# h, x_self and ten split tiles in PSUM, sixteen low parts on GpSimd: a change to a CIN tower

## The chip, the cores and the metric

The kernel runs on one core of one Trainium2 chip. The metric is the device time of one execution, in microseconds (us). It uses TensorE (PE, matmuls), VectorE (DVE), ScalarE (ACT), GpSimd (POOL), and SyncE (SP), which only issues DMAs. In this kernel TensorE writes its results to PSUM, whose banks are used as tensors of 128 partitions x 512 f32.

## The reference

39 embedding tables give e of shape 1024 x 39 x 16 (batch, field, dim). A compressed interaction network of three layers follows, then a small MLP:

```python
for i, (W, b) in enumerate(zip(Ws, bs)):
    z = jnp.einsum('bfd,bgd->bfgd', x, h)
    cur = jax.nn.relu(jnp.einsum('bfgd,fgl->bld', z, Wr) + b[None, :, None])
    if i != n - 1:
        h, direct = cur[:, :L // 2], cur[:, L // 2:]
    else:
        direct = cur
    outs.append(direct)
return jnp.concatenate(outs, axis=1).sum(-1)
...
h = relu(concat([z, dense_ctx]) @ W_top1 + b_top1)
y = relu(h @ W_top2 + b_top2) @ W_top3
```

The 128 maps of each layer are 64 that feed the next one and 64 that are summed over dim (all 128 in the last layer). Everything is f32.

## The kernel before

The 16384 columns (batch x dim) are worked in 32 chunks of 512 columns. The contraction over pairs (f, g) is cut into tiles of up to 128 pairs: 7 tiles in layer 0, where symmetric pairs are merged (117 rows), 20 in layer 1 and 20 in layer 2. For a tile VectorE forms the product z = x * h (`product`), and TensorE multiplies z by 128 columns of weights and adds into the layer's PSUM bank (`contract`).

Tiles go in jobs of two (one of one). A *native* job (N) takes z as f32 on TensorE; each tile shows as two matmul records. A *split* job (S) takes three fp32r matmuls instead: ScalarE copies z to z_hi (`split_hi`), VectorE subtracts z_lo = z - z_hi (`split_lo`), and TensorE adds w_hi z_hi + w_lo z_hi + w_hi z_lo. `GROUPS` says which job is which; before, 31 of the 47 tiles of a chunk are native and 16 are split.

In a chunk c each engine runs its own list in order: jobs1 (layer 1 of chunk c), jobs0 (layer 0 of chunk c+1), jobs2 (layer 2 of chunk c). Products of jobs2 need h of layer 1: ScalarE reads the finished bank with `relu_h` (the straight form, two activations) and `relu_h_turned` (the same rows in the other order, four activations), and in the same way jobs1 of the next chunk need h of layer 0. Layer 1 and layer 2 use the first ("straight") half of h for their first five jobs, the turned half for the last five. jobs0 thus stands between the end of jobs1 and the first product that needs h of layer 1. The rings of z are four deep, and an engine waits on semaphores that carry counts (z_made, hi_made, lo_made, z_used).

GpSimd gathers the embeddings of chunk c+3 (ten indirect DMAs, each with 128 rows of 16 f32, into one buffer `emb`) and sums the 512 columns of r01 and r2 over dim with four adds each (`sum_dims`, in `fold`). VectorE transposes `emb` in blocks (`transpose_x`), SyncE stores the result to `x_rows` in DRAM with 12 DMAs (`store_x`), and loads it back replicated as x_shift, x_self and x_quad (`load_shift`, `load_quad`). After the last chunk TensorE and ScalarE run the MLP.

## Time and profile before

| | |
|---|---|
| median of 3 runs | 1355.21 us (1354.37 to 1355.66) |
| profiled execution, its own time | 1354.55 us |
| its span, first to last instruction | 1352.7 us |
| PE busy | 1274.2 us (94%) |
| DVE busy | 1233.7 us (91%) |
| POOL busy | 731.1 us (54%) |
| ACT busy | 611.0 us (45%) |
| DMA share of its 16 engines, hardware queue | 54.5% |
| granted TensorE clock, mean | 0.999 |

The span is what the trace covers; the execution's own time is 1.85 us longer. Busy time counts an engine while an instruction of it runs; matmul records overlap, so that PE's share is an upper reading. The name in front of the arrow in a row is what the instruction writes, those behind it what it reads.

### The profile page before, as it was taken

The page shows a single profiled execution, that of the slowest core. Times are in us where ns is not written, and L with a number is a line of the kernel's source. Part 1 is how long each engine was busy: PE and PEld are TensorE (multiplying, and loading weights), DVE is VectorE, ACT ScalarE, POOL GpSimd, SP SyncE. Part 2 cuts the span into 40 slices and gives each one's busy share as a digit, 9 for nine tenths or more (in the row PEclk, how much of TensorE's full clock was granted, in tenths as well). Part 3 has the DMA queues.
Part 4 walks back from the last instruction along what each step waited for, and adds up shares of the span by engine and source line. Part 5 has one row for each costly group of instructions (what it writes and reads, how often), then busy time and mean ns, then how long its engine had stood idle before and what let it go on. Part 6 is the DMA issues. An engine that isn't in the chain of part 4 may idle for free.

```text
span 1352.7 us, 15351 instructions
## 1 busy us (share of the span) xinstructions
PE 1274.2 (94%) x3608; PEld 675.4 (50%) x3608; DVE 1233.7 (91%) x1066; ACT 611.0 (45%) x759; POOL 731.1 (54%) x613
## 2 busy tenths in 40 slices
...
GB/s 131 158 165 113 123 126 139 140 129 110 108 111 105 138 140 124 110 108 111 114 136 139 140 119 111 85 111 136 138 140 122 109 111 109 116 138 137 33 0 1
DMA packets 70283, 156.73 MB, mean 116 GB/s; under 512 B 47404, under 2 KB 58156, under 8 KB 62423
## 3 DMA queue, kind: packets, MB, share of 16 engines
q1 hardware_dynamic: 60022, 153.86, 54.5%
...
## 4 chain that ended last, share of the span: by engine, by line
PE 50%; DVE 21%; issue 15%; ACT 9%; POOL 3%; DMA 2%; DVEq 0%; ACTq 0%; POOLq 0%; SPq 0%
PE ps_layer L614 47%; DVE z L526 18%; ACT h L426 6%; DVE z_lo L534 3%; PE ps_m L634 3%; ACT z_hi L412 3%; POOL emb L357 2%; DMA emb<-table,rows_now 2%; POOL fold L374 0%; DMA bases_sb<-bases 0%; POOL fold L369 0%; ACT w_hi L402 0%; ACT z L446 0%; DVEq L524 0%; DVEq L522 0%
## 5 line engine op out<-in xcount | busy, mean ns | idle before, releaser
L614 PE MATMUL ps_layer<-z,w_all 128*128 128x512 f32 (+1 forms) x1984 | 898.1, 594 | 54.3 <-DVE z L526 54.3
L526 DVE TENSOR_TENSOR z<-x_quad,h 128x1024 f32<-128x1024 f32 x640 | 775.6, 1259 | 11.5 <-ACT h L419 6.1
L614 PEld LDWEIGHTS ps_layer<-z,w_all 128*128 128x128 f32 (+1 forms) x1984 | 377.1, 190 | 431.7 <-issue 389.5
L412 ACT ACTIVATE z_hi<-z 128x1024 fp32r<-128x1024 f32 (+1 forms) x256 | 270.8, 1058 | 651.6 <-DVE z L526 624.6
L357 POOL DMA_INDIRECT emb<-table,rows_now x320 | 427.8, 1337 | 137.9 <-issue 111.8
L534 DVE TENSOR_TENSOR z_lo<-z,z_hi 128x1024 fp32r<-128x1024 f32 (+1 forms) x256 | 331.3, 1294 | 8.2 <-ACT z_hi L412 8.1
L614 PE MATMUL ps_layer<-z_hi,w_hi 128*128 128x512 f32 (+1 forms) x512 | 279.8, 546 | 19.6 <-DVE z_lo L534 18.0
L369 POOL TENSOR_TENSOR fold<-r 128x256 f32<-128x256 f32 x64 | 78.1, 1221 | 379.3 <-ACT r L472 345.0
L614 PE MATMUL ps_layer<-z_lo,w_hi 128*128 128x512 f32 (+1 forms) x512 | 203.1, 397 | 0.0
L614 PE MATMUL ps_layer<-z_hi,w_lo 128*128 128x512 f32 (+1 forms) x512 | 202.3, 395 | 0.0
L426 ACT ACTIVATE h<-ps_layer,bias 32x512 f32<-32x512 f32 x256 | 173.9, 679 | 4.0
L526 DVE TENSOR_TENSOR z<-x_shift,x_self 117x1024 f32<-117x1024 f32 (+1 forms) x128 | 145.6, 1176 | 24.6 <-DMA x_shift<-x_rows 21.9
L614 PEld LDWEIGHTS ps_layer<-z_hi,w_hi 128*128 128x128 f32 (+1 forms) x512 | 96.5, 188 | 139.9 <-DVE z_lo L534 119.2
L374 POOL TENSOR_TENSOR fold<-fold 128x128 f32<-128x128 f32 (+1 forms) x128 | 142.9, 1116 | 22.8 <-POOL fold L374 11.4
L614 PEld LDWEIGHTS ps_layer<-z_hi,w_lo 128*128 128x128 f32 (+1 forms) x512 | 97.2, 190 | 50.5 <-issue 35.8
L614 PEld LDWEIGHTS ps_layer<-z_lo,w_hi 128*128 128x128 f32 (+1 forms) x512 | 96.0, 188 | 22.5
L378 POOL TENSOR_TENSOR sum<-fold 128x32 f32 (+1 forms) x64 | 59.1, 923 | 15.8 <-POOL fold L374 15.8
L418 ACT ACTIVATE h<-ps_layer,bias 64x512 f32<-64x512 f32 x64 | 43.8, 685 | 25.6 <-PE ps_layer L614 24.8
L419 ACT ACTIVATE h<-ps_layer,bias 64x512 f32<-64x512 f32 x64 | 43.7, 682 | 0.8
L353 POOL COPY rows_now<-rows_all 128x10 int32 (+1 forms) x32 | 22.2, 694 | 31.8 <-DVE x_t L563 20.4
L563 DVE STREAM_TRANSPOSE x_t<-emb 128x160 f32<-128x160 f32 x32 | 10.8, 338 | 23.9 <-DMA emb<-table,rows_now 23.9
L438 ACT ACTIVATE r<-ps_layer,bias 128x512 f32<-128x512 f32 x32 | 22.0, 687 | 10.7 <-PE ps_layer L614 7.1
...
## 6 DMA issues: line engine op xcount, KB each, us to landing
x_quad<-x_rows SPq DMA_DIRECT2D x128, 640.0 KB, 13.7
...
x_rows<-x_t SPq DMA_DIRECT2D x32, 8.0 KB, 1.4
```

The lines of the kernel that those rows point to most:

```text
L357: nc.gpsimd.indirect_dma_start(out=emb[:, m * D:(m + 1) * D], out_offset=None, in_=table, in_offset=bass.IndirectOffsetOnAxis(ap=rows_now[ ...
L369: nc.gpsimd.tensor_tensor(fold[:, 0:n], r[:, 0:n], r[:, n:2 * n], ALU.add).then_inc(used, 1)
L374: nc.gpsimd.tensor_tensor(fold[:, at + 2 * n:at + 3 * n], fold[:, at:at + n], fold[:, at + n:at + 2 * n], ALU.add).then_inc(folded, 1)
L378: nc.gpsimd.tensor_tensor(total[:, bass.ds(c * BC, BC)], fold[:, at:at + BC], fold[:, at + BC:at + 2 * BC], ALU.add).then_inc(folded, 1)
L412: nc.scalar.activation(z_hi[k][0:job.parts, 0:job.n, :], z[kind][k][0:job.parts, 0:job.n, :], ACT.Copy).then_inc(hi_made, 1)
L418: nc.scalar.activation(h[0:H, 0, :], ps[layer][0:H, :], ACT.Relu, bias=bias[layer][0:H, :])
L419: nc.scalar.activation(h[H:P, 0, :], ps[layer][0:H, :], ACT.Relu, bias=bias[layer][0:H, :]).then_inc(h_made[layer], 1)
L426: relu = nc.scalar.activation(h[k * R:(k + 1) * R, 1, :], ps[layer][g, :], ACT.Relu, bias=bias[layer][g, :])
L526: nc.vector.tensor_tensor(z[job.kind][k][0:rows, 0:job.n, :], x, h.rearrange("p (o n) -> p o n", o=1).broadcast_to([rows, job.n, CH]), ALU ...
L534: nc.vector.tensor_tensor(z_lo[k][0:rows, 0:job.n, :], z[SPLIT][k][0:rows, 0:job.n, :], z_hi[k][0:rows, 0:job.n, :].bitcast(F32), ALU.subt ...
L614: mm = nc.tensor.matmul(ps[bank][:], w[0:rows, at + t, :], v[0:rows, t, :], start=j is jobs[0] and t == 0 and p == 0, stop=j is jobs[-1] a ...
L634: mm = nc.tensor.matmul(ps_m[n % 4][0:w.shape[-1], :], w, v, start=first and k == 0, stop=last and k == len(terms) - 1)
```

## The change

GpSimd's work: it no longer sums over dim; instead it computes z_lo of eight jobs (16 tiles) a chunk. These are a new kind (Q in `GROUPS`, PSPLIT in the code), with z in `z_pool` in SBUF. The gathers of a chunk are spread between these subtractions in runs of 1, 1, 6, 1 and 1. The five S jobs (10 tiles, DSPLIT) keep z_lo on VectorE, but their z lies in PSUM (`z_ps`, one buffer of two banks). So 26 of 47 tiles are split and 21 are native.

PSUM: h is held in two banks (`h_straight`, `h_turned`) that layers 1 and 2 share, where h1 and h2 were two SBUF tensors; x_self is copied to a bank `self_ps` by ScalarE (`copy_self`). The four banks `ps_m` of the MLP are gone; it borrows self_ps, ps[0] and the two of h (`top_bank`).

VectorE: no transpose; the columns are now ordered batch by dim, so that `emb` (now two buffers) is stored straight from the gather by SyncE (6 DMAs a chunk, runs of 16 f32 where they were 32). The sums over dim are one `tensor_reduce` of 512 columns each, placed before the last-but-one job of jobs1 (r2 of the chunk before) and of jobs2 (r01).

TensorE: a split job now multiplies the z_hi of both tiles first and waits for z_lo only then.

```diff
-GROUPS = {0: "N2 S2 N2 N1",
-          1: "N2 S2 N2 N2 S2" + " N2 N2 S2 N2 N2",
-          2: "N2 S2 N2 N2 S2" + " N2 S2 N2 S2 N2"}
+GROUPS = {0: "N2 S2 N2 N1",
+          1: "N2 Q2 N2 S2 Q2" + " N2 Q2 S2 N2 Q2",
+          2: "N2 N2 Q2 S2 Q2" + " N2 Q2 S2 N2 Q2"}
-EARLY = 1
-RING = (4, 4)
+EARLY = 3
+RING = (4, 2, 4)
...
-        h1, h2 = sb("h1", [P, 2, CH]), sb("h2", [P, 2, CH])
-        ps_m = [pb(f"ps_m{i}") for i in range(4)]
+        h = [pb("h_straight"), pb("h_turned")]
+        z_ps = ctx.enter_context(nc.psum_tensor("z_ps", [P, 2, CH], F32))
+        self_ps = pb("self_ps")
+        ps_m = [self_ps, ps[0], h[0], h[1]]
...
+            def split_lo(job, c, q):
+
+                wait_apart(pool, hi_made[PSPLIT], count(job, c))
+                nc.gpsimd.tensor_tensor(part(z_lo, job, c, q), z_of(job, c, q), part(z_hi, job, c, q).bitcast(F32),
+                                        ALU.subtract).then_inc(lo_made[PSPLIT], 1)
...
-                    sum_dims(0, sum01, r01, r01_made, r01_used, c)
-                    if not (last and q + 3 >= QS):
-                        gather(c + 3)
-                    sum_dims(1, sum2, r2, r2_made, r2_used, c)
+                    split_lo(lo1[0], c, q)
+                    if more:
+                        gather_rows(c + 3, q + 3)
+                        gather(q + 3, 0, 1)
+                    split_lo(lo1[1], c, q)
+                    split_lo(lo1[2], c, q)
+                    if more:
+                        gather(q + 3, 1, 2)
+                    split_lo(lo1[3], c, q)
+                    if more:
+                        gather(q + 3, 2, 8)
+                    split_lo(lo2[0], c, q)
+                    split_lo(lo2[1], c, q)
+                    split_lo(lo2[2], c, q)
+                    if more:
+                        gather(q + 3, 8, 9)
+                    split_lo(lo2[3], c, q)
+                    if more:
+                        gather(q + 3, 9, GATHERS)
...
+            def copy_self(chunk):
+
+                act.wait_ge(x_self_in, 2 * SPT * 16 * (chunk + 1))
+                nc.scalar.activation(self_ps[0:P0], x_self[0:P0], ACT.Copy).then_inc(self_made, 1)
...
                     if not end:
+                        act.wait_ge(z_made[jobs2[-1].kind], count(jobs2[-1], c))
+                        relu_h_turned(0)
                         for j in early:
                             split_hi(j, c + 1, q + 1)
                     relu2(c)
...
+            def sum_dims(total, r, made, made_before, used, c):
+
+                dve.wait_ge(made, made_before)
+                nc.vector.tensor_reduce(total[:, bass.ds(c * BC, BC)], r[:].rearrange("p (b d) -> p b d", d=D),
+                                        mybir.AxisListType.X, ALU.add).then_inc(used, 1)
...
-            transpose_x(0)
-            transpose_x(1)
...
                     if j.split:
-                        pe.wait_ge(lo_made, n + RING[j.kind])
-                        s = s_at[j.layer, j.t0]
-                        passes = ((w_hi, s, z_hi[k]), (w_lo, s, z_hi[k]), (w_hi, s, z_lo[k]))
+                        s, hi, lo = s_at[j.layer, j.t0], z_hi[j.kind][k], z_lo[j.kind][k]
+                        pe.wait_ge(hi_made[j.kind], n)
+                        for t in range(j.n):
+                            tile(w_hi, s, hi, t, first=True)
+                            tile(w_lo, s, hi, t)
+                        pe.wait_ge(lo_made[j.kind], n + (RING[PSPLIT] if j.kind == PSPLIT else 1))
+                        for t in range(j.n):
+                            mm = tile(w_hi, s, lo, t, last=True)
```

GpSimd, in the middle of a chunk, before: the last add of the first sum, then the ten gathers, then the second sum.

```order
L378 ISA [waits folded]
L378 TENSOR_TENSOR sum01<-fold 128x32
L228 REGISTER_ALU
L228 REGISTER_ALU [waits folded]
L353 ISA [waits t_made]
L353 COPY rows_now<-rows_all 128x10
L228 REGISTER_ALU
L357 DMA emb<-table,rows_now 128x16 [waits rows_copied]
L357 DMA emb<-table,rows_now 128x16 x9
L369 TENSOR_TENSOR fold<-r2 128x256 [waits r2_made]
```

GpSimd now, from behind the first subtraction of a chunk to the run of six gathers: four subtractions a layer stand between the gathers, each behind a wait for ScalarE's z_hi (hi_made2 is that of kind Q).

```order
L363 ISA [waits x_stored]
L363 COPY rows_now1<-rows_all 128x10
L226 REGISTER_ALU
L369 DMA emb1<-table,rows_now1 128x16 [waits rows_copied]
L226 REGISTER_ALU
L381 TENSOR_TENSOR z_lo2_1<-z_pool1,z_hi2_1 128x1024 [waits hi_made2]
L226 REGISTER_ALU
L381 TENSOR_TENSOR z_lo2_2<-z_pool2,z_hi2_2 128x1024 [waits hi_made2]
L369 DMA emb1<-table,rows_now1 128x16
L226 REGISTER_ALU
L381 TENSOR_TENSOR z_lo2_3<-z_pool3,z_hi2_3 128x1024 [waits hi_made2]
L369 DMA emb1<-table,rows_now1 128x16 x6
```

Between `rows_now` and the last gather of a chunk there were no other instructions; now eight subtractions of a chunk's worth are among them, and the run of six gathers stands ahead of the first subtraction of layer 2.

ScalarE, at the end of jobs2, before (z1_k is a z buffer of a split job, z_hi its copy; h1 is h of layer 0).

```order
L418 ACTIVATE h1<-ps_layer0,bias0 64x512 [waits z_used0]
L419 ACTIVATE h1<-ps_layer0,bias0 64x512
L409 REGISTER_ALU
L412 ACTIVATE z_hi3<-z1_3 128x1024 [waits z_used1,z_made1]
L426 ACTIVATE h1<-ps_layer0,bias0 32x512 x4
L409 REGISTER_ALU
L412 ACTIVATE z_hi0<-z1_0 128x1024 [waits z_used1,z_made1]
L409 ISA
L412 ACTIVATE z_hi1<-z1_1 128x1024 [waits z_used1,z_made1]
L224 REGISTER_ALU
L438 ACTIVATE r2<-ps_layer2,bias2 128x512 [waits r2_used,z_used0]
```

ScalarE now, at the same place (z_hi2_k belongs to Q jobs, z_hi1_k to S jobs).

```order
L431 ACTIVATE z_hi1_1<-z_ps 128x1024 [waits z_used1,z_made1]
L431 ACTIVATE z_hi2_3<-z_pool3 128x1024 [waits z_used2,z_made2]
L449 ACTIVATE h_turned<-ps_layer0,bias0 32x512 [waits z_made2]
L449 ACTIVATE h_turned<-ps_layer0,bias0 32x512 x3
L429 ISA
L431 ACTIVATE z_hi2_0<-z_pool0 128x1024 [waits z_used2,z_made2]
L429 ISA
L431 ACTIVATE z_hi1_0<-z_ps 128x1024 [waits z_used1,z_made1]
L429 REGISTER_ALU
L431 ACTIVATE z_hi2_1<-z_pool1 128x1024 [waits z_used2,z_made2]
L222 REGISTER_ALU
L461 ACTIVATE r2<-ps_layer2,bias2 128x512 [waits r2_used,z_used2]
```

The four activations of the turned h of layer 0 stood between splits of jobs2, before the last split of it; now they stand behind the last split of jobs2 and wait for its product, and three splits of the next chunk come behind them.

VectorE, at the start of jobs1 of a chunk, before.

```order
L524 ISA [waits x_quad_in1,h1_made]
L526 TENSOR_TENSOR z0_3<-x_quad1,h1 128x1024 [waits z_used0]
L522 ISA
L526 TENSOR_TENSOR z1_1<-x_quad1,h1 128x1024 [waits lo_made]
L524 REGISTER_ALU
L526 TENSOR_TENSOR z0_0<-x_quad1,h1 128x1024 [waits z_used0]
L534 TENSOR_TENSOR z_lo1<-z1_1,z_hi1 128x1024 [waits hi_made]
L524 REGISTER_ALU
L526 TENSOR_TENSOR z0_1<-x_quad1,h1 128x1024 [waits z_used0]
L522 REGISTER_ALU
L526 TENSOR_TENSOR z1_2<-x_quad1,h1 128x1024 [waits lo_made]
```

VectorE now, at the same place.

```order
L550 ISA [waits x_quad_in1,h1_made]
L555 TENSOR_TENSOR z_nat2<-x_quad1,h_straight 128x1024 [waits z_used0]
L552 ISA
L555 TENSOR_TENSOR z_pool0<-x_quad1,h_straight 128x1024 [waits lo_made2]
L550 REGISTER_ALU
L555 TENSOR_TENSOR z_nat3<-x_quad1,h_straight 128x1024 [waits z_used0]
L554 ISA
L555 TENSOR_TENSOR z_ps<-x_quad1,h_straight 128x1024 [waits lo_made1]
L552 REGISTER_ALU
L555 TENSOR_TENSOR z_pool1<-x_quad1,h_straight 128x1024 [waits lo_made2]
L562 TENSOR_TENSOR z_lo1_0<-z_ps,z_hi1_0 128x1024 [waits hi_made1]
```

The products read h from a bank, the second and the fifth go to `z_pool` and only the fourth has its subtraction on this engine; the subtraction stands again one product behind.

## Rows read from the trace of the kernel before

**Rows 1.** Groups of instructions, shapes apart: the products of VectorE; columns: xcount | busy, mean | idle.

```profile
L526 DVE TENSOR_TENSOR z<-x_quad,h 128x1024 f32<-128x1024 f32 x640 | 775.6, 1259 | 11.5 <-ACT h L419 6.1 <-DMA x_quad<-x_rows 4.4 <-PE ps_layer L614 1.0
```

**Rows 2.** Timeline of ScalarE (start, us): the relu L438 that ends each chunk.

```profile
102.47 0.69 ACT L438 ACTIVATE r<-ps_layer,bias 128x512 f32<-128x512 f32 x1
...
610.97 0.69 ACT L438 ACTIVATE r<-ps_layer,bias 128x512 f32<-128x512 f32 x1
...
649.72 0.69 ACT L438 ACTIVATE r<-ps_layer,bias 128x512 f32<-128x512 f32 x1
...
1274.08 0.69 ACT L438 ACTIVATE r<-ps_layer,bias 128x512 f32<-128x512 f32 x1
```

**Rows 3.** Timeline of VectorE in one chunk.

```profile
645.02 1.23 DVE L534 TENSOR_TENSOR z_lo<-z,z_hi 128x1024 fp32r<-128x1024 f32 x1 [0.26 <-ACT z_hi L412]
646.16 3.49 DVE L526 TENSOR_TENSOR z<-x_quad,h 128x1024 f32<-128x1024 f32 x3
649.64 1.25 DVE L534 TENSOR_TENSOR z_lo<-z,z_hi 128x1024 fp32r<-128x1024 f32 x1
...
660.12 1.75 DVE L526 TENSOR_TENSOR z<-x_quad,h 128x1024 f32<-128x1024 f32 x1
661.79 3.93 DVE L526 TENSOR_TENSOR z<-x_shift,x_self 117x1024 f32<-117x1024 f32 x3
```

**Rows 4.** Timeline of TensorE: split, then native tiles.

```profile
617.55 0.39 PE L614 MATMUL ps_layer<-z_hi,w_lo 128*128 128x512 f32 x1
...
618.71 3.60 PE L614 MATMUL ps_layer<-z,w_all 128*128 128x512 f32 x8
...
622.38 0.39 PE L614 MATMUL ps_layer<-z_hi,w_lo 128*128 128x512 f32 x1
```

**Rows 5.** Timeline of GpSimd, beside a working VectorE, then beside an idle one.

```profile
650.89 1.96 POOL L357 DMA_INDIRECT emb<-table,rows_now  x1 [0.30 <-issue]
...
662.36 1.08 POOL L374 TENSOR_TENSOR fold<-fold 128x64 f32<-128x64 f32 x1 [0.18 <-POOL fold L374]
...
433.28 0.73 POOL L369 TENSOR_TENSOR fold<-r 128x256 f32<-128x256 f32 x1
...
434.82 0.32 POOL L374 TENSOR_TENSOR fold<-fold 128x64 f32<-128x64 f32 x1 [0.18 <-POOL fold L374]
```

**Rows 6.** Groups of GpSimd, from 0 to 415 and from 0 to 850 us.

```profile
L357 POOL DMA_INDIRECT emb<-table,rows_now x113 | 144.9, 1282 | 40.7 <-issue 30.8 <-POOL rows_now L353 9.9
...
L357 POOL DMA_INDIRECT emb<-table,rows_now x226 | 299.4, 1325 | 93.2 <-issue 74.5 <-POOL rows_now L353 18.8
```

**Rows 7.** Timeline: the two long gaps of GpSimd.

```profile
422.74 0.99 POOL L357 DMA_INDIRECT emb<-table,rows_now  x1 [12.88 <-issue]
...
858.39 0.94 POOL L357 DMA_INDIRECT emb<-table,rows_now  x1 [11.78 <-issue]
```

**Rows 8.** Groups of ScalarE instructions, shapes apart.

```profile
L412 ACT ACTIVATE z_hi<-z 128x1024 fp32r<-128x1024 f32 x224 | 236.9, 1058 | 453.5 <-DVE z L526 450.4
...
L418 ACT ACTIVATE h<-ps_layer,bias 64x512 f32<-64x512 f32 x64 | 43.8, 685 | 25.6 <-PE ps_layer L614 24.8
...
L402 ACT ACTIVATE w_hi<-w_all 128x256 fp32r<-128x256 f32 x7 | 2.3, 402 | 11.9 <-DMA w_all<-w 11.9
...
L500 ACT ACTIVATE x_shift<-ps_m 1x512 f32<-1x512 f32 x2 | 1.2, 587 | 3.9 <-PE ps_m L634 3.9
```

**Rows 9.** Timeline of the start: a gather behind its copy, SyncE's stores, TensorE's first products.

```profile
23.95 0.19 POOL L353 COPY rows_now<-rows_all 128x10 int32<-128x10 int32 x1 [5.78 <-DVE x_t L563]
24.95 0.96 POOL L357 DMA_INDIRECT emb<-table,rows_now  x1 [0.81 <-POOL rows_now L353]
...
23.88 5.51 SPq L276 DMA_DIRECT2D x_rows<-x_t  x12
30.49 0.33 SPq L282 DMA_DIRECT2D x_self<-x_rows  x1
...
59.58 3.63 PE L614 MATMUL ps_layer<-z,w_all 128*128 128x512 f32 x4 [3.67 <-DVE z L526]
```

More of the change, by code:

```diff
@@ L65, in layer_jobs @@
     for g in GROUPS[layer].split():
-        jobs.append(Job(layer, t, int(g[1]), "NS".index(g[0])))
+        jobs.append(Job(layer, t, int(g[1]), KINDS.index(g[0])))
         t += jobs[-1].n
@@ L438, in relu2 @@
                 nc.scalar.activation(r2[:], ps[2][:], ACT.Relu, bias=bias[2][:]).then_inc(r2_made, 1)
-            last_split = [j for j in jobs2 if j.split][-1]
-            assert last_split.t0 >= M1 // P
             def relu_top(n, to, bias_m, m):
                 act.wait_ge(ps_m_made, n + 1)
-                nc.scalar.activation(to, ps_m[n % 4][:], ACT.Relu, bias=bias_m[:, m:m + 1]).then_inc(ps_m_read, 1)
-            early = [j for j in jobs1 if j.split][:EARLY]
-            splits2 = [j for j in jobs2 if j.split]
+                nc.scalar.activation(to, top_bank(n)[:], ACT.Relu, bias=bias_m[:, m:m + 1]).then_inc(ps_m_read, 1)
+            splits1, splits0, splits2 = [[j for j in jobs if j.split] for jobs in (jobs1, jobs0, jobs2)]
+            early = splits1[:EARLY]
+            half2 = jobs2[len(jobs2) // 2 - 1]
+            assert half2.tx + half2.n == TX and not half2.turned
+            copy_self(0)
             for j in first_jobs:
-                split_hi(j, None, 0)
-            relu_h(0, h1, first_jobs[-1], None)
-            relu_h_turned(0, h1)
+                if j.split:
+                    split_hi(j, None, 0)
+            relu_h(0, first_jobs[-1], None)
+            relu_h_turned(0)
             for j in early:
@@ L538, in layer @@
-            def layer(jobs, c, q, h, wait_for):
-                pending = []
-                for g, j in enumerate(jobs):
-                    wait_for(j)
-                    x = x_shift[0:P0, j.t0:j.t0 + j.n, :] if j.layer == 0 else x_tiles(j, q)
-                    product(j, c, q, x, h if j.layer == 0 else h[:, j.turned, :])
-                    if j.kind == SPLIT:
-                        pending.append((g, j))
-                    if pending and pending[0][0] <= g - LAG:
-                        split_lo(pending.pop(0)[1], c, q)
-                for _, j in pending:
-                    split_lo(j, c, q)
+                dve.wait_ge(hi_made[DSPLIT], count(job, c))
@@ new lines, in split_lo, with layer @@
+                nc.vector.tensor_tensor(part(z_lo, job, c, q), z_of(job, c, q), part(z_hi, job, c, q).bitcast(F32),
+                                        ALU.subtract).then_inc(lo_made[DSPLIT], 1)
+            def layer(jobs, c, q, wait_for, late=lambda: None):
+                pending = None
+                for j in jobs:
+                    wait_for(j)
+                    if j is jobs[-2]:
+                        late()
+                    assert not (pending and j.kind == DSPLIT)
+                    if j.layer == 0:
+                        product(j, c, q, x_shift[0:P0, j.t0:j.t0 + j.n, :], self_ps[0:P0])
+                    else:
+                        product(j, c, q, x_tiles(j, q), h[j.turned][:])
+                    if pending:
+                        split_lo(pending, c, q)
+                    pending = j if j.kind == DSPLIT else None
+                assert not pending
```

268 lines of the change are left out of this document (130 added, 138 removed).

## The prediction

> **What bounds the kernel now.** I read the busy shares first (PE 94%, DVE 91%), and they do not decide. Then the timelines. Steady chunks are 649.72 - 610.97 = 38.75 us apart, 38.76 with rounding [rows 2]; over the 30 chunks between the first and the last relu of that group there are 1171.6 us, 8.8 more than 30 x 38.76, which two disturbed chunks take (below).
>
> TensorE: a pass of a split tile takes (618.71 - 617.55) / 5 = 0.232 us. The eight native records take until a pass before 622.38, so 3.44 / 8 = 0.43 each, 0.86 a native tile against 0.696 a split one [rows 4]. A chunk is 31 x 0.86 + 16 x 0.696 = 37.8 us: TensorE idles 1.0 us of each.
>
> VectorE: a full product or subtraction starts 1.14 us behind the one in front; a subtraction that waited for z_hi takes some 0.06 more ahead of it (three products and the next start: 3.48) [rows 3]. But where GpSimd adds, one product takes 1.75, and three 3.93 instead of 3.49: 0.95 us for one sum, 1.9 for the two of a chunk. The sum is 23 x 1.14 + 0.6 (the half job) + 8 x 1.20 + 0.3 (transpose) + 1.9 + 0.3 (the wait of 0.26 in [rows 3]) = 38.9 us. That is the chunk. In all 640 products it idled 11.5 us [rows 1]. VectorE sets the pace, and TensorE is 1 us behind it. So moving work off VectorE pays at first in full, and after 1 us only what TensorE gives too.
>
> **GpSimd's price.** Beside an idle VectorE an add of 256 takes 0.73 and one of 64 takes 0.32; beside a working one the 64 take 1.08 [rows 5]. So 0.41 / 192 = 2.14 ns an element, and 1024 elements are 0.73 + 768 x 0.00214 = 2.4 us, if VectorE does not hold it up. A gather takes 0.96 alone and 1.96 under VectorE [rows 9, 5], plus 0.3 of issue. In each of these VectorE reads both inputs from SBUF. The Trainium skill, "SBUF — State Buffer", section "Who interferes with whom", says that such an instruction contends with a GpSimd one that reads SBUF, and that one with at most a single SBUF input does not; the trace agrees with the first half (1.08 against 0.32), and no row shows the second. After the change every product has one input in PSUM, and so have the five subtractions; the reduce has one input. I take the contention as gone; rival (d) has the price if it is not.
>
> **The change, part by part.**
> TensorE: ten tiles go from 0.86 to 0.696: a chunk is 21 x 0.86 + 26 x 0.696 = 36.2 us, 1.6 less.
> VectorE: 23 x 1.14 + 0.6 + 5 x 1.20 + two reduces. A reduce of 512 costs as the half job, 0.6. Sum 34.0 us; plus x for each of the 31 instructions that touch PSUM or are new. No row has VectorE on PSUM. The nearest are ScalarE's [rows 8]: copies from SBUF of 1024 and 256 (1058, 402) make 621 ns for 512 columns; the relu of 512 from PSUM takes 685, +64; the one copy from PSUM, on one partition, takes 587, -34. I take x = 0.05, nearer to the full-width row, with 0 and 0.07 as bounds of that reading. VectorE then needs 34.0 + 31 x 0.05 = 35.6, less than TensorE. The Trainium skill, "VectorE: DVE Perf Modes", section on the TRN2 errata, gives 58 fixed cycles from SBUF and 120 from PSUM at 0.96 GHz. By that estimate x would be 0.065, and the total below would be some 6 us more.
> ScalarE: five more splits, 0.68 for self_ps: 611.0 / 32 = 19.1 becomes 25.1 of a chunk. It has room; only its order matters.
> GpSimd: eight subtractions at 2.5 with their gap, ten gathers at 1.26, and the copy of rows with its wait (0.2 + 0.8 + 0.3) = 33.9 of a chunk. Room for 2 to 3 us, so its order matters too.
>
> **The loop.** All four are near 36, so I follow one chunk. E is when TensorE ends jobs1. Relu_h takes 2 x 0.69 and the hops 0.07: VectorE starts jobs2 at E + 1.45. Its ten products, two subtractions and the reduce end at + 12 x 1.14 + 2 x 0.06 + 0.6 + 0.1 = E + 15.95 + 13x. On ScalarE there follow z_hi of that last job (1.06), the turned h of layer 0, which now waits for it (4 x 0.69), and z_hi of the first Q job of the next chunk (1.06), with 0.06 between: E + 20.9 + 13x. GpSimd: its subtraction 2.4; copy of rows 0.2, its wait 0.81, the first gather 0.96 and 0.3 of issue, 2.3 [rows 9]; subtraction for the second Q job, 2.4; 0.1 of hops: E + 28.1 + 13x. TensorE, without a stall, would have ended jobs0 (5.7), jobs2 (4 x 1.72 + 6 x 1.39 = 15.2) and N, Q, N, S of jobs1 (6.2) at E + 27.1, and wants z_lo at + 0.93 = 28.0. From that z_lo it has 0.46 + two natives and three splits, 7.6: the next E is E + 36.2 + 13x + 0.1. So a chunk is 36.3 + 13x: at x = 0.05 it is 36.95, TensorE stalling 0.8 in it. I walked the rest in the same way: VectorE reaches the last Q job of jobs1 at E + 30.4 + 26x, and its z_lo (2.4 + 1.1 later, with GpSimd free at about E + 31.9) still lets jobs1 end at E + 35 + 26x, so the other path is shorter. The six gathers end 5.7 behind E, when the first z_hi of jobs2 is due at 6.0. The two reads of h through shared banks cost nothing: the straight half is rewritten after five jobs of jobs2, the turned one while VectorE is in the first five jobs of jobs1.
>
> **The two gaps.** GpSimd waited 12.88 and 11.78 us in front of a gather [rows 7]: behind the 113th and the 226th gather of the program [rows 6]. The chunks in which they lie are the only ones out of step, so the two cost the 8.8 us above. The spacing is one of gathers, whatever else runs. Counted in tens, both fall now into the run of six (fourth and seventh gather of a chunk), ahead of the first z_lo of jobs2. It would be ready at E + 8.5 and TensorE wants it at E + 10.1 to 10.5: slack 2 us against a mean of 12, so 10 each, 20 in all, 11.3 more than now.
>
> **The ends.** The stores of the first chunk begin at 23.88 with twelve DMAs in 5.51, and the loads behind them at 30.49 [rows 9]. Six DMAs take half; copy_self adds 0.7, and no wait for a transpose stands in it. TensorE's first product of the loop comes at 57.1 instead of 59.58. The 5 more weight splits lie under the load of x_quad. The last chunk gains 1.6 and loses 1 in the two-bank order of the MLP (-0.7); the MLP itself is unchanged.
>
> **Sum.** 1354.55 - 2.5 - 31 x (38.76 - 36.95) - 0.7 + 11.3 = 1306.5; the profiled execution lay 0.7 under the median, so **1307 us**.
>
> **Rivals.**
> (a) Forecast, x from 0 to 0.08, chunk 36.3 to 37.3: 1287 to 1319. Chance 0.55.
> (b) GpSimd is the bound: its subtractions take 2.7 and gathers keep colliding, or the gaps in front of its waits are larger. At 8 x 2.8 + 10 x 1.4 + 1.3 = 37.7 a chunk, 1330; it shows in waits of PE for z_lo of GpSimd. For it: 1.96 us gathers. Against it: they came under two-input work only. 0.17.
> (c) TensorE alone, 36.2 a chunk, the gaps costing as now: 1354.55 - 2.5 - 79.4 - 0.7 + 0.7 = 1273, to 1284 with part of the gaps. It needs the walk's 0.8 to vanish. 0.07.
> (d) The other side: PSUM operands are dear on VectorE. 34.0 + 31x reaches the break-even of 38.76 - 0.26 = 38.5 (where the start's gain and the gaps' loss are counted) at x = 0.145. At x = 0.2 VectorE needs 40.2 a chunk, 1.7 over it, and the time is 1355 + 31 x 1.7 = 1408. For it: no row of VectorE on PSUM. Against: ScalarE's penalty is at most 0.064. The same side is reached if GpSimd's lock holds against one-input work: beside 35.6 us of its own VectorE has room for 2.9, so 0.36 us lost to each of the eight subtractions turns the sign, and all of their 2.4 us would give some 1860 us. The Trainium skill, "GPSIMD Engine Reference", section "Engine selection", advises against two-input elementwise work on GpSimd, some twice as slow as on VectorE. The rows agree (2.4 against 1.14), and that costs time only if GpSimd becomes the bound, as in (b). 0.16.
> (e) No change within 0.2%, chunk 38.4 to 38.6: 0.05.
>
> A measurement of this kernel tells 0.2% (2.7 us) from no change. Faster is (a) + (b) + (c) = 0.79, the same 0.05, slower 0.16. The likeliest case alone spans 1287 to 1319. The range must hold 8 in 10: (a), (b) and (e) up to 1345 and the nearer part of (c): 1280 to 1345.
>
> **What the changed profile would show.** Period of the relu of layer 2 near 36.95. Products of VectorE at a pitch of 1.19 with none at 1.7; if pitch is 1.14, x is 0; at 1.3 (d) is right. GpSimd's 128x1024 at 2.4 us, gathers all near 0.95: if they are 1.96, the lock does not depend on the second input, (b) or (d). TensorE stalled for z_lo of GpSimd in front of the second Q job of jobs1, 0.8 us. Two gaps of 12 us at the 113th and 226th gather, with TensorE idle some 10 each. I am wrong if a wait not in the walk (x_self_in in front of copy_self, x_stored in front of the rows' copy, r2_used) shows more than 0.3 us a chunk.

## The result and the profile after

The changed kernel takes 1276.96 us (median, 1276.07 to 1277.98) beside 1354.79 us for the kernel before on the same chip: a ratio of 0.9426, 95% interval 0.9409 to 0.9442. The profiled execution took 1277.06 us, its span is 1275.2 us. The forecast was 1307 us with a range of 1280 to 1345: the sign was right, the size was not, and the time lies 3 us below the range, in rival (c).

The page of the changed kernel; columns: busy us, share of the span, instructions.

```profile
span 1275.2 us, 15965 instructions
PE 1214.3 (95%) x3928; PEld 742.7 (58%) x3928; DVE 1087.4 (85%) x1009; ACT 773.2 (61%) x956; POOL 921.9 (72%) x613
PEclk9889999999999999999999999999999999999997
PE 93%; DMA 3%; POOL 2%; issue 1%; SPq 1%; ACT 0%; DVE 0%; ACTq 0%; POOLq 0%
```

VectorE fell to 85%, and the chain that ended last is 93% TensorE. Its groups with the shapes apart answer to [rows 1, 5, 8] (L555 are the products, L562 VectorE's low parts, L381 GpSimd's, L369 the gathers, L431 z_hi, L449 the turned h, L585 the sum):

```profile
L381 POOL TENSOR_TENSOR z_lo<-z_pool,z_hi 128x1024 fp32r<-128x1024 f32 x256 | 609.5, 2393 | 208.2 <-ACT z_hi L431 203.9
L369 POOL DMA_INDIRECT emb<-table,rows_now x320 | 306.9, 959 | 95.6 <-issue 57.0 <-POOL rows_now L363 25.2 <-ACT z_hi L431 0.8
L431 ACT ACTIVATE z_hi<-z_pool 128x1024 fp32r<-128x1024 f32 x256 | 270.5, 1057 | 251.7 <-DVE z_pool L555 246.6
L449 ACT ACTIVATE h_turned<-ps_layer,bias 32x512 f32<-32x512 f32 x256 | 164.9, 644 | 4.0
L562 DVE TENSOR_TENSOR z_lo<-z_ps,z_hi 128x1024 fp32r<-128x1024 f32 x128 | 156.2, 1220 | 11.5 <-ACT z_hi L431 11.5
L555 DVE TENSOR_TENSOR z_pool<-x_quad,h_straight 128x1024 f32<-128x1024 f32 x128 | 155.1, 1212 | 0.0
L555 DVE TENSOR_TENSOR z_nat<-x_quad,h_straight 128x1024 f32<-128x1024 f32 x128 | 152.8, 1214 | 85.4 <-ACT h_straight L442 83.2 <-DMA x_quad<-x_rows 2.2
L431 ACT ACTIVATE z_hi<-z_ps 128x1024 fp32r<-128x1024 f32 x128 | 130.5, 1019 | 8.9 <-DVE z_ps L555 1.2
L585 DVE TENSOR_REDUCE sum<-r 128x512 f32 x56 | 37.9, 676 | 0.0
```

No product is long any more (mean 1212, it was 1259), no gather is stretched (959, with 1.96 us among those of before), and GpSimd's subtraction takes the 2.4 us of the estimate. VectorE now waits 83.2 us in all for h: it is no longer the bound.

ScalarE's relu of layer 2 is L461 here and answers to [rows 2] (timeline; start, us):

```profile
105.73 0.67 ACT L461 ACTIVATE r<-ps_layer,bias 128x512 f32<-128x512 f32 x1
...
612.52 0.67 ACT L461 ACTIVATE r<-ps_layer,bias 128x512 f32<-128x512 f32 x1
...
648.72 0.67 ACT L461 ACTIVATE r<-ps_layer,bias 128x512 f32<-128x512 f32 x1
...
1191.63 0.67 ACT L461 ACTIVATE r<-ps_layer,bias 128x512 f32<-128x512 f32 x1
1234.46 0.69 ACT L461 ACTIVATE r<-ps_layer,bias 128x512 f32<-128x512 f32 x1 [8.27 <-PE ps_layer L640]
```

A chunk is 648.72 - 612.52 = 36.20 us, just the 21 x 0.86 + 26 x 0.696 of TensorE, and all 30 together are 1085.9 = 30 x 36.20: none is disturbed. The pauses of 12 us did not come.

At the start and at the end it is worse than forecast. Timelines of ScalarE, TensorE and VectorE (in square brackets the idle time ahead and what ended it), then the windows (columns: length, busy (count) of each engine, PEclk, DMA share, GB/s) of the start and of the top MLP:

```profile
62.36 0.69 ACT L455 ACTIVATE r<-ps_layer,bias 64x512 f32<-64x512 f32 x1
72.55 0.60 ACT L436 ACTIVATE self_ps<-x_self 117x512 f32<-117x512 f32 x1 [9.51 <-DMA x_shift<-x_rows]
73.09 1.04 ACT L431 ACTIVATE z_hi<-z_pool 128x1024 fp32r<-128x1024 f32 x1
...
56.77 3.78 PE L640 MATMUL ps_layer<-z_nat,w_all 128*128 128x512 f32 x4 [3.69 <-DVE z_nat L555]
74.18 0.80 PE L640 MATMUL ps_layer<-z_hi,w_hi 128*128 128x512 f32 x1 [5.00 <-ACT z_hi L431]
...
75.21 1.23 DVE L562 TENSOR_TENSOR z_lo<-z_ps,z_hi 128x1024 fp32r<-128x1024 f32 x1 [7.66 <-ACT z_hi L431]
```

```profile
69.00:80.00 11.00, 5.51 (x13) 3.80 (x13) 4.79 (x5) 3.79 (x5) 4.51 (x3) 0.69 0.99 201
1230.00:1247.00 17.00, 16.22 (x42) 6.79 (x40) 0.69 (x1) 2.65 (x4) 0.00 (x0) 1.00 0.00 0
1247.00:1261.00 14.00, 14.00 (x17) 4.58 (x17) 0.00 (x0) 1.11 (x2) 0.00 (x0) 0.51 0.00 0
1261.00:1275.00 14.00, 10.40 (x24) 3.53 (x22) 0.00 (x0) 3.60 (x6) 0.00 (x0) 1.00 0.00 0
```

The loop's first product is there at 56.77, as forecast (57.1; 59.58 before [rows 9]). But copy_self of chunk 1 (L436) stands in ScalarE's queue ahead of z_hi of layer 1 and waits 9.51 us for the load of chunk 1. Two z_hi are late, VectorE waits 7.66 and TensorE 5.00 us, and the granted clock falls to its lower level, 0.69 as a mean over that stretch. From 1247 to 1261 TensorE has the lower level again (0.51), with no wait in that stretch: its last wait before, 0.78 us, ended at 1242.07, and one of 1.76 us at 1213.18.

The difference of the two spans, forecast less measured, is 1304.7 - 1275.2 = 29.5 us. For it: periods +22.5 (30 x 0.75), pauses that did not come +20.1, last period +0.9. Against it: the first relu of layer 2 came 7.5 us later than the forecast implies (105.7, not 98.2), and the end behind the last relu took 40.7 us instead of the 34.2 of before, -6.5.

### The profile page after: what moved, and what is told of

It reads as the page before. It is cut to its first block, busy times and chain, and to the rows that moved or that the text cites. A ratio compares the mean times of both kernels' runs of the same rounds, so it can differ in the third digit from the quotient of the medians.

```text
span 1275.2 us, 15965 instructions
## 1 busy us (share of the span) xinstructions
PE 1214.3 (95%) x3928; PEld 742.7 (58%) x3928; DVE 1087.4 (85%) x1009; ACT 773.2 (61%) x956; POOL 921.9 (72%) x613
## 4 chain that ended last, share of the span: by engine, by line
PE 93%; DMA 3%; POOL 2%; issue 1%; SPq 1%; ACT 0%; DVE 0%; ACTq 0%; POOLq 0%
PE ps_layer L640 90%; POOL emb L369 1%; PE self_ps L675 1%; DMA x_shift<-x_rows 1%; DMA emb<-table,rows_now 1%; PE ps_layer L675 1%; PE h_turned L675 1%; PE h_straight L675 1%; DMA x_rows<-emb 1%; SPq L286 1%; POOL z_lo L381 0%; DVE z_nat L555 0%; DMA bases_sb<-bases 0%; ACT z_pool L466 0%; ACT x_quad L466 0%
## 5 line engine op out<-in xcount | busy, mean ns | idle before, releaser
L381 POOL TENSOR_TENSOR z_lo<-z_pool,z_hi 128x1024 fp32r<-128x1024 f32 x256 | 609.5, 2393 | 208.2 <-ACT z_hi L431 203.9
L640 PE MATMUL ps_layer<-z_nat,w_all 128*128 128x512 f32 (+1 forms) x1344 | 622.2, 595 | 49.1 <-DVE z_nat L555 49.1
L431 ACT ACTIVATE z_hi<-z_pool 128x1024 fp32r<-128x1024 f32 x256 | 270.5, 1057 | 251.7 <-DVE z_pool L555 246.6
L640 PEld LDWEIGHTS ps_layer<-z_nat,w_all 128*128 128x128 f32 (+1 forms) x1344 | 254.8, 190 | 273.5 <-issue 246.0
L369 POOL DMA_INDIRECT emb<-table,rows_now x320 | 306.9, 959 | 95.6 <-issue 57.0
L555 DVE TENSOR_TENSOR z_nat<-x_quad,h_straight 128x1024 f32<-128x1024 f32 x128 | 152.8, 1214 | 85.4 <-ACT h_straight L442 83.2
L562 DVE TENSOR_TENSOR z_lo<-z_ps,z_hi 128x1024 fp32r<-128x1024 f32 (+1 forms) x160 | 195.4, 1221 | 11.5 <-ACT z_hi L431 11.5
L431 ACT ACTIVATE z_hi<-z_ps 128x1024 fp32r<-128x1024 f32 (+1 forms) x160 | 163.4, 1021 | 48.8 <-DVE z_ps L555 41.1
L449 ACT ACTIVATE h_turned<-ps_layer,bias 32x512 f32<-32x512 f32 x256 | 164.9, 644 | 4.0
L555 DVE TENSOR_TENSOR z_pool<-x_quad,h_straight 128x1024 f32<-128x1024 f32 x128 | 155.1, 1212 | 0.0
L555 DVE TENSOR_TENSOR z_pool<-x_quad,h_turned 128x1024 f32<-128x1024 f32 x128 | 155.0, 1211 | 0.0
L555 DVE TENSOR_TENSOR z_nat<-x_quad,h_turned 128x1024 f32<-128x1024 f32 x128 | 154.8, 1209 | 0.0
L555 DVE TENSOR_TENSOR z_nat<-x_shift,self_ps 117x1024 f32<-117x1024 f32 (+1 forms) x96 | 99.1, 1033 | 33.3 <-ACT self_ps L436 33.3
L555 DVE TENSOR_TENSOR z_ps<-x_quad,h_turned 128x1024 f32<-128x1024 f32 x64 | 78.2, 1222 | 0.0
L555 DVE TENSOR_TENSOR z_ps<-x_quad,h_straight 128x1024 f32<-128x1024 f32 x64 | 78.2, 1222 | 0.0
```

Source lines behind the costliest of these rows:

```text
L369: nc.gpsimd.indirect_dma_start(out=emb[q % 2][:, m * D:(m + 1) * D], out_offset=None, in_=table, in_offset=bass.IndirectOffsetOnAxis(ap=ro ...
L381: nc.gpsimd.tensor_tensor(part(z_lo, job, c, q), z_of(job, c, q), part(z_hi, job, c, q).bitcast(F32), ALU.subtract).then_inc(lo_made[PSPLI ...
L431: nc.scalar.activation(part(z_hi, job, c, q), z_of(job, c, q), ACT.Copy).then_inc(hi_made[kind], 1)
L449: relu = nc.scalar.activation(h[1][k * R:(k + 1) * R, :], ps[layer][g, :], ACT.Relu, bias=bias[layer][g, :])
L555: nc.vector.tensor_tensor(z_of(job, c, q), x, h.rearrange("p (o n) -> p o n", o=1).broadcast_to([job.parts, job.n, CH]), ALU.mult).then_in ...
L562: nc.vector.tensor_tensor(part(z_lo, job, c, q), z_of(job, c, q), part(z_hi, job, c, q).bitcast(F32), ALU.subtract).then_inc(lo_made[DSPLI ...
```

## The experiments

Twelve kernels. Theory A, mine: VectorE and GpSimd shut each other out while VectorE's instruction reads two inputs from SBUF, and the PSUM operands took that away. Its rival, B: PSUM helps only through slightly shorter relus. C and D are on the pauses, E on the clock, F and G on queues. Ratios are to the kernel before. Periods are those of the relu of layer 2.

**1. h and x_self read from SBUF again.** The rest of the change stays.

```diff
-        h = [pb("h_straight"), pb("h_turned")]
+        h = [sb("h_straight", [P, CH]), sb("h_turned", [P, CH])]
+        top_ps = [pb("top_ps0"), pb("top_ps1")]
...
-                        product(j, c, q, x_shift[0:P0, j.t0:j.t0 + j.n, :], self_ps[0:P0])
+                        product(j, c, q, x_shift[0:P0, j.t0:j.t0 + j.n, :], x_self[0:P0])
...
```

(copy_self goes, and the products wait for the load itself)

> The changed kernel with h and x_self read from SBUF by VectorE's products (x_self as it is loaded, so that ScalarE's copy of it is gone; the banks of the top MLP stay). Theory A, VectorE and GpSimd hold each other up while both read two SBUF inputs, and the PSUM operands took that away: GpSimd's 1024-column subtraction leaves its 2.39 us and a gather its 0.96, VectorE's products leave their 1.21, VectorE (33.8 of 36.2 us a chunk busy) becomes the bound, and a chunk takes 42 to 56 us: 1450 to 1850 us. Theory B, PSUM only makes ScalarE's relus 0.04 us shorter and nothing is contended: a chunk stays at 36.2 us and the time within 8 us of 1277, perhaps 5 below it, because ScalarE's queue at the start no longer holds a copy.

1706.5 us, ratio 1.2575 (1.2533 to 1.2618); a chunk is 48.9 to 50.8 us. Timeline of GpSimd, then of VectorE (L382 is the low part, L553 the products, x1 each):

```profile
707.98 3.20 POOL L382 TENSOR_TENSOR z_lo<-z_pool,z_hi 128x1024 fp32r<-128x1024 f32 x1 [2.70 <-ACT z_hi L432]
711.33 1.77 POOL L370 DMA_INDIRECT emb<-table,rows_now  x1
...
707.77 1.21 DVE L553 TENSOR_TENSOR z_pool<-x_quad,h_straight 128x1024 f32<-128x1024 f32 x1
708.90 3.36 DVE L553 TENSOR_TENSOR z_nat<-x_quad,h_straight 128x1024 f32<-128x1024 f32 x1
712.19 1.22 DVE L553 TENSOR_TENSOR z_ps<-x_quad,h_straight 128x1024 f32<-128x1024 f32 x1
```

GpSimd's subtraction begins under a product, gets through 0.8 us late (3.20 for 2.39), and ends at 711.18. The product issued at 708.90 ends at 712.26, 1.08 behind it, which is near the usual pitch of 1.13: the two ran one after the other. A holds. The same split with h and x_self in SBUF, and z_ps still in PSUM, is 26% slower than the kernel before.

**2. Only the product of VectorE's own split jobs in SBUF.**

```diff
-        z_ps = ctx.enter_context(nc.psum_tensor("z_ps", [P, 2, CH], F32))
+        z_ps = sb("z_ps", [P, 2, CH])
```

> The changed kernel with the product of VectorE's five own split jobs in SBUF rather than in z_ps. Theory A: the five z_lo of a chunk read two SBUF inputs again and lose up to 1.2 us each where they lie beside GpSimd; VectorE has 2.4 us of idle time a chunk, so that the chunk goes from 36.2 to 36.2 to 39.5 us: 1277 to 1385 us, most likely near 1300. Theory B: no more than 0.2 us a chunk, 1277 to 1284 us.

1472.5 us, ratio 1.0876 (1.0831 to 1.092), a chunk 42.94 us. The groups, shapes apart:

```profile
L562 DVE TENSOR_TENSOR z_lo<-z_ps,z_hi 128x1024 fp32r<-128x1024 f32 x128 | 409.4, 3198 | 11.8 <-ACT z_hi L431 10.7
L555 DVE TENSOR_TENSOR z_nat<-x_quad,h_straight 128x1024 f32<-128x1024 f32 x128 | 152.5, 1212 | 26.2 <-ACT h_straight L442 23.9 <-DMA x_quad<-x_rows 2.2
```

The direction is A's, the size beyond its range: one z_lo costs 3.20 us instead of 1.22, so it loses 2.0 and not 1.2. The products with h in PSUM stay at 1.21 in the same run.

**3. The kernel before with h alone in PSUM**, nothing else of the change.

```diff
-        h1, h2 = sb("h1", [P, 2, CH]), sb("h2", [P, 2, CH])
-        ps_m = [pb(f"ps_m{i}") for i in range(4)]
+        h1, h2 = [ctx.enter_context(nc.psum_tensor(name, [P, 2, CH], F32)) for name in ("h1", "h2")]
+        ps_m = [pb("ps_m0")[:], h1[:, 0, :], h1[:, 1, :], h2[:, 0, :]]
...
```

(the rest of the edit fits the MLP at the end to these banks)

> The kernel before with h alone in PSUM (two tensors of two banks, which the top MLP shares; its first half goes through three banks with its relus behind the second split job, which may cost or give some 2 us at the end). Theory A: the 20 products of layers 1 and 2 no longer contend, they take 1.21 rather than 1.26 us, a gather beside them about 1.0 rather than 1.96, and the chunk falls from 38.76 to the 37.8 that TensorE needs: 1318 to 1328 us, with the two long gaps of GpSimd gone or harmless. Theory B, operands in PSUM change nothing but the relus: 38.6 to 38.8 us a chunk, 1350 to 1358 us, and both gaps stay.

1320.0 us, ratio 0.9733 (0.9701 to 0.9766), a chunk 37.79 us, which is TensorE's 37.8. The groups, shapes apart (L529 are the products, L360 the gathers, L537 the low parts, which still read two SBUF inputs):

```profile
L529 DVE TENSOR_TENSOR z<-x_quad,h 128x1024 f32<-128x1024 f32 x640 | 744.6, 1211 | 25.2 <-ACT h L422 18.0 <-DMA x_quad<-x_rows 4.0 <-PE ps_layer L617 3.1
L360 POOL DMA_INDIRECT emb<-table,rows_now x320 | 342.5, 1070 | 135.7 <-issue 109.7 <-POOL rows_now L356 26.1
L537 DVE TENSOR_TENSOR z_lo<-z,z_hi 128x1024 fp32r<-128x1024 f32 x224 | 289.5, 1293 | 4.2
```

Products went from 1259 to 1211 ns and gathers from 1337 to 1070, while the low parts stayed where they were. So 35 of the 78 us need no further tile to be split and no work to leave VectorE. The pauses stayed, 8.53 and 13.98 us, and cost 0 and 2.6 us of the chunks that they lie in. Theory A had them gone or harmless: the first was harmless, the second not quite.

**4. The ten gathers of a chunk in one run.**

```diff
+                    for j in lo1:
+                        split_lo(j, c, q)
+                    if more:
+                        gather_rows(c + 3, q + 3)
+                        gather(q + 3, 0, GATHERS)
+                    for j in lo2:
+                        split_lo(j, c, q)
...
```

(the five runs of gathers between the single subtractions go)

> The changed kernel with the ten gathers of a chunk in one run at the place of the run of six (they were in five runs). Theory C, the 12 us gaps of GpSimd at the 113th and 226th gather came from the length of the run: they return, and cost 8 to 22 us, 1285 to 1299 us. Theory A, they came with VectorE's hold on GpSimd: no gap returns, and the chunk stays at 36.2 us, 1277 us, unless the four more gathers ahead of the first subtraction of layer 2 (3.8 us) make TensorE wait for it, which would show as a wait for GpSimd z_lo in every chunk.

1336.8 us, ratio 0.985 (0.981 to 0.9889). C falls: the longest pause among gathers is 1.2 us, and neither the 113th nor the 226th has one above 0.7. The 60 us above the changed kernel come from order. Waits in the whole run; columns: engine and line, what for, total us, times, longest:

```profile
POOL emb L369 <- issue: 88.8, 286, 1.2
DVE z_nat L543 <- ACT h_straight L430: 132.5, 32, 7.6
PEld ps_layer L628 <- POOL z_lo L381: 58.1, 30, 4.6
```

The low part of the first job of layer 2 is four gathers later and TensorE waits for it in every chunk; periods lie between 37.65 and 39.7 us.

**5. The kernel before with its gathers behind both sums.**

```diff
-                    if not (last and q + 3 >= QS):
-                        gather(c + 3)
                     sum_dims(1, sum2, r2, r2_made, r2_used, c)
+                    if not (last and q + 3 >= QS):
+                        gather(c + 3)
```

> The kernel before with the ten gathers of a chunk behind both sums of GpSimd (they stood between them), some 9 us later, when the four x_quad loads (12.6 us to landing) have gone through. Theory D, at the 113th and 226th gather GpSimd waits until the gathers issued ahead have landed, which takes 10 us only while the x_quad loads fill the queues: both pauses shrink to 4 us or less, the periods of 43.4 and 42.8 us fall to 38.8, 1345 to 1348 us. Rival, each such gather costs 12 us wherever it lies: both pauses stay, and 1345 to 1356 us by what they hold up.

1553.7 us, ratio 1.1459 (1.1431 to 1.1486), far off both. Timeline of GpSimd at the 114th gather, then of VectorE at a transpose:

```profile
478.64 0.95 POOL L357 DMA_INDIRECT emb<-table,rows_now  x1 [0.30 <-issue]
482.69 1.45 POOL L357 DMA_INDIRECT emb<-table,rows_now  x1 [3.10 <-issue]
...
722.07 0.34 DVE L563 STREAM_TRANSPOSE x_t<-emb 128x160 f32<-128x160 f32 x1 [7.98 <-DMA emb<-table,rows_now]
```

On the pauses D got what it expected: 3.1 us both times instead of 12.9 and 11.8. The last gather issued ahead of each pause landed at 480.9 and 993.2 us, and the next one began 1.8 us later both times (482.69 and 994.99). But the transpose stands in VectorE's queue ahead of layer 2, and now waits for the gathers in every chunk (at least 45.4 us each while there are gathers). I had moved the gathers past it without asking who waits for them.

**6. copy_self behind all but the last z_hi of layer 1.**

```diff
+                    for j in splits1[EARLY:-1]:
+                        split_hi(j, c, q)
                     if not end:
                         copy_self(c + 1)
-                    for j in splits1[EARLY:]:
-                        split_hi(j, c, q)
+                    split_hi(splits1[-1], c, q)
```

> The changed kernel with ScalarE's copy of the next chunk's x_self moved behind all but the last of the z_hi of layer 1, so that a late x_self_in no longer holds them. Theory A, the copy's wait for the second load of x_shift (9.51 us at 72.6 us) is what stops TensorE for 5.0 us from 69.2 us on and leads to the low clock of 72.9 to 79.7 us: the first relu of layer 2 falls from 105.7 to 98 to 101 us, the chunk stays at 36.2 us: 1269 to 1273 us. Rival, the load itself comes late for the products of layer 0, so that the wait moves there: 1274 to 1278 us.

1269.1 us, ratio 0.9372 (0.9349 to 0.9395). ScalarE at the start:

```profile
65.42 1.03 ACT L431 ACTIVATE z_hi<-z_ps 128x1024 fp32r<-128x1024 f32 x1
72.40 0.60 ACT L436 ACTIVATE self_ps<-x_self 117x512 f32<-117x512 f32 x1 [5.95 <-DMA x_shift<-x_rows]
```

The copy waits as before, but the z_hi are out; TensorE stands 0.7 and 1.4 us instead of 5.0, the lower clock does not come at 73, the first relu of layer 2 falls from 105.7 to 99.8. That is 6.0 of the 7.5 us that the forecast missed at the start.

**7. x_self alone from SBUF**, no copy at all, h and z_ps in PSUM (the second pair of lines of experiment 1).

> The changed kernel with the products of layer 0 reading x_self from SBUF as it is loaded (no copy by ScalarE), h and z_ps still in PSUM. Theory A, only work with two SBUF inputs is held up: of VectorE the four products of layer 0 alone lie against GpSimd's gathers, which go to 1.8 to 2.0 us beside them and the products to 1.8 us, while the products of layers 1 and 2 stay at 1.21; VectorE's 2.4 us of idle time behind them takes most of it: 36.2 to 37.5 us a chunk, and the start is 5 us shorter, 1270 to 1310 us. Rival, the whole gain of PSUM comes from h and z_ps: 36.2 us a chunk, 1269 to 1272 us.

1267.5 us, ratio 0.9359 (0.9334 to 0.9383), not to be told from experiment 6; a chunk 36.20. The collisions are there, VectorE then GpSimd:

```profile
615.45 3.39 DVE L552 TENSOR_TENSOR z_nat<-x_shift,x_self 117x1024 f32<-117x1024 f32 x1
620.88 2.35 DVE L552 TENSOR_TENSOR z_nat<-x_quad,h_straight 128x1024 f32<-128x1024 f32 x2 [0.31 <-ACT h_straight L442]
...
617.91 1.77 POOL L369 DMA_INDIRECT emb<-table,rows_now  x1 [0.15 <-issue]
```

The product takes 3.39 us, beside one of GpSimd's subtractions, where the expectation had 1.8 beside gathers alone. The collisions use up VectorE's 2.4 us of slack (0.31 is left) and cost nothing. Of the three PSUM tensors, x_self gives nothing here and its copy costs at the start.

**8. A second gather between the first two subtractions of layer 1.**

```diff
-                        gather(q + 3, 0, 1)
+                        gather(q + 3, 0, 2)
...
```

(and the single gather two subtractions later goes)

> The changed kernel with the second single gather of a chunk moved ahead of the second subtraction of layer 1 (two gathers stand there instead of one). In the changed kernel's trace GpSimd's low part of that job is ready 0.52 us before TensorE takes it. Theory F, the walk of the prediction has the right mechanism and only its durations were off: one more gather (1.25 us a place in the row) makes TensorE wait 0.7 us in every chunk, the chunk goes from 36.20 to 36.9 us and the time by some 22 us, to 1297 to 1302 us. Rival, the wait is caught up by slack that the walk does not see: 36.2 us a chunk, 1277 us.

1301.5 us, ratio 0.9597 (0.957 to 0.9623), a chunk 37.09. TensorE:

```profile
632.41 0.73 PE L638 MATMUL ps_layer<-z_lo,w_hi 128*128 128x512 f32 x2 [0.63 <-POOL z_lo L381]
```

F holds: the cycle of the prediction's walk exists, at the very job that it named, and in the changed kernel it is 0.5 us short of being the bound. The 1.25 us more of this run made 0.89 us a chunk, 0.16 more than I worked out.

**9. 28 tiles split**, layer 0 `S2 N2 S2 N1`, on top of 6.

> The kernel with the copy moved (the run above), with one more job split: layer 0 is S2 N2 S2 N1, 28 tiles of 47 split rather than 26, the low part of the two by VectorE. Theory A, nothing is contended and TensorE alone sets the chunk: it falls by two times 0.164 us, from 36.20 to 35.87, which over 30 chunks is 10 us less than the run above: 1259 to 1264 us. Rival, VectorE, which idles 2.4 us a chunk and gets 1.2 us more, or ScalarE's queue makes TensorE wait: 36.0 us a chunk or more, 1264 us and above.

1263.6 us, ratio 0.9316 (0.9294 to 0.9338), a chunk 35.99 instead of 35.87: two thirds of the gain, so the rival is right that something else than TensorE's matmuls adds to the chunk. The z_lo of the first Q job of layer 1 ends 0.05 us before TensorE takes it.

**10. Two relus of the top MLP early**, on top of 6.

```diff
+                    if end:
+                        act.wait_ge(top_in, 8 * 16)
+                        for m in range(2):
+                            relu_top(m, hid1[0][:, m, :], bt1, m)
                     split_hi(splits2[0], c, q)
...
```

> The kernel with the copy moved, with the relus of the top MLP's first two tiles ahead of the first two z_hi of layer 2 in the last chunk. Theory A, the wait of 1.76 us of TensorE for a free bank goes, and nothing else moves: 1.5 to 2 us below the run with the copy moved alone. Theory E, that wait and those that follow lead to the low clock of 1247 to 1260.7 us: 6 to 8 us below it. Rival: the z_hi that come later now make TensorE wait as long, no difference.

1264.2 us, ratio 0.9326 (0.9306 to 0.9347): 4.9 below experiment 6, between the two expectations, with intervals that just part. In its profile the granted clock stays at the upper level from 63.8 us to the end, and the wait of 1.76 is gone. In experiment 6, with the wait, the lower level came once behind it, for 6.8 us from 1209 on, and not at 1247: the piece wanders. The profiles of the changed kernel and of experiments 6 to 9 all have the wait and such a piece of 6.8 to 13.7 us behind it; those of 10 to 12 have neither. But two executions of experiment 9, with the wait, had a mean clock of 0.999, and one of experiment 11, without it, had 0.992. So that the wait causes the piece is likely and not shown.

**11. 9 and 10 together, and the tenth gather moved up to the ninth.**

> The kernel with the copy moved, 28 tiles split and the early relus of the top MLP, with the tenth gather of a chunk moved up to the ninth, where GpSimd idles 1.6 us. In the run with 28 tiles alone the low part of the second Q job of layer 1 was ready 0.05 us before TensorE took it, and the chunk took 35.99 us, not the 35.87 of the matmuls. Theory F: with the gather out of the way the chunk falls to 35.87 to 35.88 us, 3.5 us over 30 chunks, and with the 4.9 us of the early relus the time is 1254 to 1257 us. Rival, the 0.12 us a chunk are TensorE's own: 1257 to 1260 us.

1259.4 us, ratio 0.9303 (0.9286 to 0.9321), a chunk 36.00: F falls here. (The z_lo that its expectation speaks of is that of the first Q job of layer 1, not of the second.) GpSimd, then ScalarE:

```profile
604.40 2.39 POOL L381 TENSOR_TENSOR z_lo<-z_pool,z_hi 128x1024 fp32r<-128x1024 f32 x1 [1.24 <-ACT z_hi L429]
...
600.63 2.62 ACT L447 ACTIVATE h_turned<-ps_layer,bias 32x512 f32<-32x512 f32 x4
603.18 1.04 ACT L429 ACTIVATE z_hi<-z_pool 128x1024 fp32r<-128x1024 f32 x1
```

With the gather away GpSimd simply waits 1.24 us for a z_hi that stands behind four relus.

**12. The four relus cut in two and two, that z_hi between them**, on top of 11.

```diff
-                        relu_h_turned(0)
-                        for j in early:
+                        relu_h_turned(0, range(0, 2))
+                        split_hi(early[0], c + 1, q + 1)
+                        relu_h_turned(0, range(2, QUADS))
+                        for j in early[1:]:
```

> The run before (28 tiles, gather moved up) with ScalarE's four relus of h_turned of layer 0 cut in two and two, and the z_hi of the first split job of layer 1 between them. In the run before, GpSimd waits 1.24 us for that z_hi, which stands behind all four relus (600.63 to 603.18 us) though its product was there at 601.8 us, and its low part is ready 0.05 us before TensorE takes it. Theory G, this queue order of ScalarE and not the gather is what holds the chunk at 35.99 us: it falls to 35.87 or 35.88 us and the time by 3 to 4 us, to 1255 to 1257 us. Rival: the next margin in the row (0.31 us, at the second Q job) or VectorE, whose z_lo of the S job comes later, holds it: 35.9 us or more, no difference beyond 2 us.

1255.7 us, ratio 0.9261 (0.9238 to 0.9283), a chunk 35.87: TensorE's own sum. G holds. This is the fastest of the kernels, 21 us below the changed one.

No run takes back TensorE's new order of passes (z_hi of both tiles first) alone. An estimate from the changed kernel's rows: the second Q job of layer 1 starts at 617.10 us, and its z_lo is there at 617.5. In the old order TensorE would stand 0.4 us there in each chunk, some 12 us in all.

## Why the prediction was wrong

**Right.** These were right: TensorE's 36.2 us; that the contention would go, which decides everything (experiments 1 and 2) and for which no row of before stood; GpSimd's 2.4 us, worked out from adds of 64 and 256; the loop's start at 57; the sign. Before, only the first half of the rule in the Trainium skill, "SBUF — State Buffer", section "Who interferes with whom", could be seen. The second, that an instruction with at most one SBUF input leaves GpSimd alone, is now borne out: 959 ns a gather and 1212 a product in one run. That the second to issue is blocked wholly, which the same page of the Trainium skill says in its section "Summary: rules for kernel authors", experiment 1 shows too.

**The step "x = 0.05".** Measured: products with one operand in PSUM start 1.13 us apart, against 1.14 before, and a subtraction that reads PSUM takes 1220 ns, against 1.23 to 1.25 us. So x is 0. In the walk it stood 13 times: 0.65 of the 0.75 us that a chunk came out too long, 20 us over 30 chunks. I had taken the row of a relu with bias as the price of reading PSUM. The clean pair came with the change: ScalarE's z_hi of 1024 takes 1019 from PSUM and 1057 from SBUF, so PSUM is cheaper there too. The Trainium skill, "VectorE: DVE Perf Modes", section on the TRN2 errata, gives VectorE 120 cycles from PSUM against 58 from SBUF; this case's 1.13 against 1.14 us doesn't confirm that, and the measurement decides.

**The step "TensorE stalling 0.8".** The rest of the walk was 0.64 us too long. VectorE's ten products end 0.15 us earlier, h_turned and its neighbours on ScalarE take 0.2 less, and GpSimd's hand-overs 0.3 less (no 0.3 of issue lies between a gather and a subtraction: 614.10 with 0.99, next start 615.10). Timelines of GpSimd and TensorE at that job:

```profile
614.10 0.99 POOL L369 DMA_INDIRECT emb<-table,rows_now  x1 [0.81 <-POOL rows_now L363]
615.10 4.75 POOL L381 TENSOR_TENSOR z_lo<-z_pool,z_hi 128x1024 fp32r<-128x1024 f32 x2
...
618.03 0.63 PE L640 MATMUL ps_layer<-z_lo,w_hi 128*128 128x512 f32 x2
```

The first of the two ends at 617.5 and TensorE takes it at 618.03, just when the walk had it. So 0.8 of stall was 0.5 of slack, and a walk made of rounded-up rows turned one into the other. The mechanism is real (experiment 8).

**The step "the two gaps ... 20 in all".** The count of gathers is right (a pause stood behind the 113th and 226th in 3 as well), the "12 each whatever else runs" is not. I had the number of the gather and not what it waited for. The pauses of 8.5 to 14 us all came with the x_quad loads on the queues; without them it is 3.1 us (experiment 5), 0.6 and 0.3 in experiment 4 and none in the changed kernel, where the longest wait ahead of any gather inside a run is 0.3 us. D fits all of these: GpSimd would wait there for gathers already issued, at the pace at which the queues let them through, and in experiment 5 it starts again 1.8 us after the last of them has landed. The exact rule stays open: which ones it waits for was not tried, nor why behind the 113th.

**What the sum left out.** The first relu of layer 2 came 7.5 us late; 6.0 of them are the wait of copy_self in the first chunk and the clock that fell behind it (experiment 6). The prediction named x_self_in ahead of copy_self as what could make it wrong, but asked only for 0.3 us a chunk; it is nothing in the loop and 9.51 us once. The end behind the last relu took 6.5 us more, with 13.7 us at the lower clock in it; in experiment 6, with none there, it took 34.2 us as before. These two losses hid a third of the error (14.0 of 43.5 us): without them the time would have been some 1263. So it is in part luck that the time lies in (c) and just 3 us below the range: (c) has the chunk right, but it keeps the pauses as they were (8.8 us), which are gone, and has neither of these losses.

The chances were at fault too. At x = 0 the walk gives 36.3, so that nearly all of the stall hung on x. And the stall was a difference of two times near 28 us, each a sum of a dozen rows. A chance of 0.07 for (c) was far too little for that.
